# Feed-forward stage: halves over the inner dimension in place of halves over the tokens

**Profiler page.** How to read it: one execution, slowest core, us unless ns; L and a number is a source line. 1 busy time by engine, 2 the same in 40 slices (tenths; PEclk the granted TensorE clock), 3 DMA queues, 4 the chain that set the end, 5 groups by cost and what they waited for, 6 DMA issues and landing times.

```text
span 6114.7 us, 48362 instructions; the slowest of 8 cores (6085.1 to 6114.7 us)
## 1 busy us (share of the span) xinstructions
PE 4143.5 (68%) x16260; PEld 1331.6 (22%) x16260; DVE 907.8 (15%) x1428; ACT 1930.2 (32%) x2199; POOL 250.0 (4%) x470
## 2 busy tenths in 40 slices
PE   3565565456465554777777778778878878778777
PEld 1121222122122211233322323111111111111113
DVE  2212222221222132111001110000000000000002
ACT  2212222222212122000000000466656666666650
POOL 0000000000000000000000000000000000000000
PEclk7787787778677877999889998888888888888889
DMA  3633222212221211555555555200000010000006
GB/s 68 138 105 79 65 93 68 70 66 91 60 78 67 77 31 26 96 100 98 98 95 96 100 97 105 44 23 19 14 14 14 14 28 14 14 14 14 14 11 155
DMA packets 165593, 378.58 MB, mean 62 GB/s; under 512 B 76008, under 2 KB 92392, under 8 KB 153832
## 3 DMA queue, kind: packets, MB, share of 16 engines
q0 software_dynamic: 77952, 289.44, 22.1%
q1 hardware_dynamic: 87400, 86.05, 4.7%
HBM read 505.47 MB, written 58.72 MB: 92 GB/s over the span
## 4 chain that ended last, share of the span: by engine, by line
PE 61%; DVE 12%; ACT 12%; DMA 8%; issue 6%; DVEq 1%; ACTq 1%; SPq 0%; POOLq 0%; POOL 0%
PE ps_b L288 8%; PE ps_a L1139 7%; PE ps_b L1380 6%; PE ps_a L1244 6%; PE ps_a L1249 5%; PE ps_a L1354 5%; PE ps_d L1390 5%; PE ps_b L1385 4%; PE ps_d L1394 4%; DMA wffn<-dn 3%; PE ps_b L1295 3%; PE ps_a L366 2%; DVE trow L338 2%; ACT e L1374 2%; DMA xe<-xTb 2%
## 5 line engine op out<-in xcount | busy, mean ns | idle before, releaser
L1374 ACT ACTIVATE e<-ps_a,bias_sb 128x1024 bf16<-128x1024 f32 x1024 | 1140.2, 1113 | 457.2 <-PE ps_a L1359 451.4
L1244 PE MATMUL ps_a<-xn_bf,wffn 128*128 128x512 bf16 x1408 | 568.6, 404 | 277.9 <-DVE h_bf L1270 257.8
L1249 PE MATMUL ps_a<-xn_bf,wffn 128*128 128x512 bf16 x1408 | 567.4, 403 | 0.0
L327 PE MATMUL ps_d<-sq_b,mask_bf 128*1 128x512 bf16 x160 | 89.9, 562 | 701.1 <-ACT sq_b L322 571.4
L1354 PE MATMUL ps_a<-q_bf,ktb 64*128 64x512 bf16 x1024 | 415.1, 412 | 111.5 <-DVE xn_bf L1439 99.1
L1380 PE MATMUL ps_b<-e,vtb 128*128 128x512 bf16 x1024 | 403.0, 394 | 63.8 <-ACT e L1374 50.2
L1359 PE MATMUL ps_a<-q_bf,ktb 64*128 64x512 bf16 x1024 | 416.0, 413 | 0.0
L1262 ACT ACTIVATE tmp<-ps_a,gs_sb 128x512 f32<-128x512 f32 x88 | 60.5, 687 | 1110.0 <-PE ps_a L1249 1109.9
L1385 PE MATMUL ps_b<-e,vtb 128*128 128x512 bf16 x1024 | 403.9, 394 | 0.0
L1394 PE MATMUL ps_d<-e,ones_col_bf 128*1 128x512 bf16 x1024 | 402.1, 393 | 0.0
L288 PE MATMUL ps_b<-wvbuf,xnb 128*128 128x512 bf16 x1536 | 358.2, 394 | 63.5 <-ACT v_stage L305 63.5
(11 more groups left out here) (128 smaller groups left out, 3608.2 us busy)
## 6 DMA issues: line engine op xcount, KB each, us to landing
wffn<-gu POOLq DMA_DIRECT2D x176, 512.0 KB, 6.9
wvbuf<-wv_c POOLq DMA_DIRECT2D x56, 1024.0 KB, 7.2
wffn<-dn POOLq DMA_DIRECT2D x64, 704.0 KB, 8.5
wbuf<-wk_c POOLq DMA_DIRECT2D x48, 512.0 KB, 5.7
xbb<-xTb POOLq DMA_DIRECT2D x32, 512.0 KB, 9.6
kT_s<-kstage SPq DMA_DIRECT2D x64, 256.0 KB, 2.3
v_s<-v_stage SPq DMA_DIRECT2D x32, 512.0 KB, 4.5
ktb<-kT_s SPq DMA_DIRECT2D x16, 1024.0 KB, 5.1
```

What stands on the lines that cost most here:

```text
L1244: p.emit("pe", lambda E, kch=kch, par=par, tile=tile, gsl=gsl: E.matmul(t["ps_a"][:, par * 1024: par * 1024 + 512], wffn[:, gsl * 2048 + k ...
L1249: mm = lambda E, kch=kch, par=par, tile=tile, usl=usl: E.matmul(t["ps_a"][:, par * 1024 + 512: par * 1024 + 1024], wffn[:, UOFF + usl * 20 ...
L1374: ev = p.inc("act", "ac", 1, lambda E, par=par, h=h: E.activation(t["e12"][:, par * 1024:(par + 1) * 1024], ps_a[:, par * 1024:(par + 1) * ...
```

**Starting point.**

- time before, median of 2 runs: 6144.49 us (6122.7 to 6166.29)
- time of the profiled execution: 6116.21 us
- span of its slowest core: 6114.7 us
- spans of the 8 cores: 6085.1 to 6114.7 us
- TensorE busy, share of the span: 4143.5 us, 68%
- feed-forward part, first matmul to last: about 2446 to 3852 us
- matmuls in it: 4,224 of 128x128 by 128x512
- granted TensorE clock in it: 0.91 of full

**Reference program.**

```python
xn = _layernorm(x)
x = x + attn(xn, Wq, Wk, Wv, Wo, ...) + ffn(xn, gate_w, up_w, down_w, ...)

def ffn(x, gate_w, up_w, down_w, gate_s, up_s, down_s):   # hidden 2048, inner 5632
    g = einsum('th,ih->ti', x, gate_w) * gate_s
    u = einsum('th,ih->ti', x, up_w) * up_s
    hdn = silu(g) * u
    return einsum('ti,hi->th', hdn, down_w) * down_s
```

**Modification.** The two passes are now over halves of the inner dimension (22 chunks each), and each pass handles all 1,024 tokens. A gate and up chunk has 64 matmuls in place of 32, its weights come in one load of 1 MB, and SiLU, scaling and product work on 1,024 columns. Odd chunks put gate into ps_b. The wait of TensorE for the product of the chunk before stays. The down projection runs in each pass over 22 inner chunks: 44 matmuls for each of 16 output chunks, and one load for each, in a ring of two slots in place of three. In the second pass VectorE scales into tmp0 and then adds that to acc. Each weight is loaded once.

```diff
     ent2 = ctx2.enter_context
     scope_barrier(p)
     t["acc"] = ent(nc.sbuf_tensor("acc", [128, 16 * 1024], F32))
-    t["h_bf"] = ent2(nc.sbuf_tensor("h_bf", [128, ICH * 512], BF16, side="right"))
-    t["wffn"] = ent2(nc.sbuf_tensor("wffn", [128, 8448], BF16, side="right"))
+    t["h_bf"] = ent2(nc.sbuf_tensor("h_bf", [128, 22 * 1024], BF16, side="right"))
+    t["wffn"] = ent2(nc.sbuf_tensor("wffn", [128, 8192], BF16, side="right"))
     gring = Ring(p, "rg", 2, "pool")
-    uring = Ring(p, "ru", 2, "pool")
-    dring = Ring(p, "rd", 3, "pool")
+    dring = Ring(p, "rd", 2, "pool")
     wffn = t["wffn"]
-    UOFF = 4096
-    for tile in range(2):
-        gufree = {"dv": p.ct["dv"]}
+    ps_a, ps_b = t["ps_a"], t["ps_b"]
+    for ip in range(2):
+        hv_prev = p.ct["dv"]
         p.wait("dve", "pe")
         p.wait("pool", "pe")
-        for ich in range(ICH):
-            par = ich % 2
+        for il in range(22):
+            ich = ip * 22 + il
             gi, gsl, gkey = gring.load(lambda s: (lambda E, ich=ich, s=s: E.dma_start(
-                out=wffn[:, s * 2048:(s + 1) * 2048], in_=gu[ich][:, 0:2048])))
-            ui, usl, ukey = uring.load(lambda s: (lambda E, ich=ich, s=s: E.dma_start(
-                out=wffn[:, UOFF + s * 2048:UOFF + (s + 1) * 2048], in_=gu[ich][:, 2048:4096])))
-            for sem, val in gufree.items():
-                p.wait("pe", sem, val)
+                out=wffn[:, s * 4096:(s + 1) * 4096], in_=gu[ich])))
+            if il % 2 == 0:
+                gps = ps_a[:, 0:1024]
+                ups = ps_a[:, 1024:2048]
+            else:
+                gps = ps_b[:, 0:1024]
+                ups = ps_a[:, 0:1024]
+            p.wait("pe", "dv", hv_prev)
             p.wait("pe", *gkey)
-            p.wait("pe", *ukey)
             for kch in range(KCH):
-                p.emit("pe", lambda E, kch=kch, par=par, tile=tile, gsl=gsl: E.matmul(
-                    t["ps_a"][:, par * 1024: par * 1024 + 512],
-                    wffn[:, gsl * 2048 + kch * 128: gsl * 2048 + (kch + 1) * 128],
-                    t["xn_bf"][:, kch * 1024 + tile * 512: kch * 1024 + (tile + 1) * 512],
-                    start=(kch == 0), stop=(kch == KCH - 1)))
-                mm = lambda E, kch=kch, par=par, tile=tile, usl=usl: E.matmul(
-                    t["ps_a"][:, par * 1024 + 512: par * 1024 + 1024],
-                    wffn[:, UOFF + usl * 2048 + kch * 128: UOFF + usl * 2048 + (kch + 1) * 128],
-                    t["xn_bf"][:, kch * 1024 + tile * 512: kch * 1024 + (tile + 1) * 512],
-                    start=(kch == 0), stop=(kch == KCH - 1))
-                if kch == KCH - 1:
-                    gv = p.inc("pe", "pe", 1, mm)
-                else:
+                for tile in range(2):
+                    mm = lambda E, kch=kch, tile=tile, gsl=gsl, gps=gps: E.matmul(
+                        gps[:, tile * 512:(tile + 1) * 512],
+                        wffn[:, gsl * 4096 + kch * 128: gsl * 4096 + (kch + 1) * 128],
+                        t["xn_bf"][:, kch * 1024 + tile * 512: kch * 1024 + (tile + 1) * 512],
+                        start=(kch == 0), stop=(kch == KCH - 1))
                     p.emit("pe", mm)
+            if il % 2 == 1:
+                p.wait("pe", "ac")
+            for kch in range(KCH):
+                for tile in range(2):
+                    mm = lambda E, kch=kch, tile=tile, gsl=gsl, ups=ups: E.matmul(
+                        ups[:, tile * 512:(tile + 1) * 512],
+                        wffn[:, gsl * 4096 + 2048 + kch * 128: gsl * 4096 + 2048 + (kch + 1) * 128],
+                        t["xn_bf"][:, kch * 1024 + tile * 512: kch * 1024 + (tile + 1) * 512],
+                        start=(kch == 0), stop=(kch == KCH - 1))
+                    if kch == KCH - 1 and tile == 1:
+                        gv = p.inc("pe", "pe", 1, mm)
+                    else:
+                        p.emit("pe", mm)
             gring.consumed(gi, "pe")
-            uring.consumed(ui, "pe")
             p.wait("act", "pe", gv)
             p.wait("act", "dv")
-            p.inc("act", "ac", 1, lambda E, par=par, ich=ich: E.activation(
-                t["tmp1"][:, 512:1024],
-                t["ps_a"][:, par * 1024: par * 1024 + 512],
-                AF.Silu, scale=t["gs_sb"][:, ich:ich + 1]))
+            p.inc("act", "ac", 1, lambda E, ich=ich, gps=gps: E.activation(
+                t["tmp1"][:, 0:1024], gps[:], AF.Silu, scale=t["gs_sb"][:, ich:ich + 1]))
             p.wait("dve", "ac")
-            p.inc("dve", "dv", 1, lambda E, par=par, ich=ich: E.tensor_scalar(
-                t["tmp0"][:, 0:512], t["ps_a"][:, par * 1024 + 512: par * 1024 + 1024],
+            p.inc("dve", "dv", 1, lambda E, ich=ich, ups=ups: E.tensor_scalar(
+                t["tmp0"][:, 0:1024], ups[:],
                 t["us_sb"][:, ich:ich + 1], 0.0, ALU.mult, ALU.add))
-            p.inc("dve", "dv", 1, lambda E, par=par, ich=ich: E.tensor_tensor(
-                t["h_bf"][:, ich * 512:(ich + 1) * 512], t["tmp0"][:, 0:512],
-                t["tmp1"][:, 512:1024], ALU.mult))
-            gufree = {"dv": p.ct["dv"]}
+            hv = p.inc("dve", "dv", 1, lambda E, il=il: E.tensor_tensor(
+                t["h_bf"][:, il * 1024:(il + 1) * 1024], t["tmp0"][:, 0:1024],
+                t["tmp1"][:, 0:1024], ALU.mult))
+            hv_prev = hv
         dfree = [{"dv": p.ct["dv"]}, {"dv": p.ct["dv"]}]
         p.wait("pool", "pe")
         for hch in range(16):
             par = hch % 2
-            d0, s0, k0 = dring.load(lambda s: (lambda E, hch=hch, s=s: E.dma_start(
-                out=wffn[:, s * 2816:(s + 1) * 2816], in_=dn[hch][:, 0:2816])))
-            d1, s1, k1 = dring.load(lambda s: (lambda E, hch=hch, s=s: E.dma_start(
-                out=wffn[:, s * 2816:(s + 1) * 2816], in_=dn[hch][:, 2816:5632])))
+            di, dsl, dkey = dring.load(lambda s: (lambda E, hch=hch, ip=ip, s=s: E.dma_start(
+                out=wffn[:, s * 2816:(s + 1) * 2816], in_=dn[hch][:, ip * 2816:(ip + 1) * 2816])))
             for sem, val in dfree[par].items():
                 p.wait("pe", sem, val)
             if hch == 0:
-                p.wait("pe", "dv", gufree["dv"])
-            p.wait("pe", *k0)
-            for ich in range(22):
-                p.emit("pe", lambda E, ich=ich, par=par, s0=s0: E.matmul(
-                    t["ps_b"][:, par * 512:(par + 1) * 512],
-                    wffn[:, s0 * 2816 + ich * 128: s0 * 2816 + (ich + 1) * 128],
-                    t["h_bf"][:, ich * 512:(ich + 1) * 512],
-                    start=(ich == 0), stop=False))
-            p.wait("pe", *k1)
-            for ich in range(22, ICH):
-                mm = lambda E, ich=ich, par=par, s1=s1: E.matmul(
-                    t["ps_b"][:, par * 512:(par + 1) * 512],
-                    wffn[:, s1 * 2816 + (ich - 22) * 128: s1 * 2816 + (ich - 21) * 128],
-                    t["h_bf"][:, ich * 512:(ich + 1) * 512],
-                    start=False, stop=(ich == ICH - 1))
-                if ich == ICH - 1:
-                    dv_ = p.inc("pe", "pe", 1, mm)
-                else:
-                    p.emit("pe", mm)
-            dring.consumed(d0, "pe")
-            dring.consumed(d1, "pe")
+                p.wait("pe", "dv")
+            p.wait("pe", *dkey)
+            for il in range(22):
+                for tile in range(2):
+                    mm = lambda E, il=il, tile=tile, par=par, dsl=dsl: E.matmul(
+                        ps_b[:, par * 512:(par + 1) * 512] if False else
+                        t["ps_a"][:, par * 1024 + tile * 512: par * 1024 + (tile + 1) * 512],
+                        wffn[:, dsl * 2816 + il * 128: dsl * 2816 + (il + 1) * 128],
+                        t["h_bf"][:, il * 1024 + tile * 512: il * 1024 + (tile + 1) * 512],
+                        start=(il == 0), stop=(il == 21))
+                    if il == 21 and tile == 1:
+                        dv_ = p.inc("pe", "pe", 1, mm)
+                    else:
+                        p.emit("pe", mm)
+            dring.consumed(di, "pe")
             p.wait("dve", "pe", dv_)
-            p.inc("dve", "dv", 1, lambda E, hch=hch, par=par, tile=tile: E.tensor_scalar(
-                t["acc"][:, hch * 1024 + tile * 512: hch * 1024 + (tile + 1) * 512],
-                t["ps_b"][:, par * 512:(par + 1) * 512],
-                t["ds_sb"][:, hch:hch + 1], 0.0, ALU.mult, ALU.add))
-            dfree[par] = {"dv": p.ct["dv"]}
+            if ip == 0:
+                fv = p.inc("dve", "dv", 1, lambda E, hch=hch, par=par: E.tensor_scalar(
+                    t["acc"][:, hch * 1024:(hch + 1) * 1024],
+                    t["ps_a"][:, par * 1024:(par + 1) * 1024],
+                    t["ds_sb"][:, hch:hch + 1], 0.0, ALU.mult, ALU.add))
+            else:
+                p.inc("dve", "dv", 1, lambda E, hch=hch, par=par: E.tensor_scalar(
+                    t["tmp0"][:, 0:1024], t["ps_a"][:, par * 1024:(par + 1) * 1024],
```

(6 more changed lines are left out.)

**Predicted.** TensorE was taken to set the pace in the feed-forward part, its gaps being what could be won. 132 us less at unchanged clock, minus 37 us given back, made 95 us: 6144 - 95 = 6049 us, range 5985 to 6120.

**After the run.** Faster: a run takes 3.0% less time than it did.

| | before | after |
|---|---|---|
| median of all runs | 6136.15 us (10 runs, 6105.23 to 6437.55) | 5993.33 us (11 runs, 5936.42 to 6307.64) |
| time of the profiled execution | 6116.21 us | 5937.44 us |
| span of its slowest core | 6114.7 us (core 1) | 5935.9 us (core 7) |
| ratio, after to before | | 0.9702, 95% interval 0.9652 to 0.9753 |

The medians hold some executions in which one die ran at a lower clock than the other, and the ratio leaves those out. 0.9702 of 6144.49 us is 5961 us. The change made the kernel 3.0% faster, clearly more than the 95 us (1.5%) that the prediction gave.

The account below looks back on a forecast made before the run.

Parts of the forecast that it names:

- Gate and up stops: Before gate and up chunks: TensorE's waits for the chain fall from 257.8 us to 189 us, 69 us less.
- Waits for second down loads: In the down projection: about 65 of the 79.6 us that TensorE waits for each chunk's second weight load go.
- The longer last eviction: At the very end, behind the down projection's matmuls: the second eviction instruction adds about 2 us.
- Clock in gate and up: In gate and up: with shorter gaps the granted clock moves from 0.93 toward 0.85, giving back an estimated 37 us.
- Clock in down: In the down stretch: granted clock 0.85 before the change; the sum has no term for a change of it.
- The failed step: In the feed-forward part: gate and up, with more gaps, got clock 0.93, down, with fewer, 0.85; shorter gaps lower it.
- The named way to no gain: In gate and up and down: matmuls keep passing per 0.335 and 0.325 us whatever the gaps; no gain, about 6140 us.

**Why the prediction was right or wrong.**

The prediction was 6049 us, 95 us less than 6144, with a range of 5985 to 6120. The measured ratio of 0.9702 (0.9652 to 0.9753) is 183 us less, or 5961 us: faster, as forecast, but by nearly twice as much, and below the range. A gain of over 2% had been given a chance of 0.26. The main cause of the outcome is that TensorE no longer stops for down weights. The two down stretches fell from 458.8 to 323.4 us, 135 of the 181 us that the feed-forward part lost. They fell in two parts: 82 us of waiting (95.4 to 13.7), and 54 us because the matmuls behind the waits had run at half clock. When each down chunk of the changed kernel loaded its weights twice again, 123 of the 135 us came back (446.9 us). When the kernel before skipped one of its two down loads and used the other twice, with its order of matmuls and its PSUM layout as they were, its down stretches fell to the same 323 us.

Term by term, predicted against measured:

- Gate and up stops: 69 us less by a chain of 4.5 us that runs half as often. Measured 72 us less (257.8 to 185.3) with stops of 4.37 us. Right. The estimated durations of 1.1, 1.3 and 1.2 us came out as 1.114, 1.283 and 1.225.
- Waits for second down loads: 65 of 79.6 us to go. All 79.6 us went, since a load of 704 KB landed in a median of 6.1 us (8.5 before) behind 44 matmuls of some 9.5 us. 15 us undersized.
- The longer last eviction: 2 us more. From the last down matmul to the first of the attention it was 12.4 us before and 14.3 after. Right.
- Clock in gate and up: 37 us given back. Measured 28 us (TensorE's matmul time 679.6 to 707.5 us). Near in size by luck: the 37 us had no working, and the reason was wrong, since it was not the smaller idle time that cost the clock. The half clock came behind all 42 stops of 4.4 us and more, where it had come behind 25 of 85 stops of 3.0 us.
- Clock in down: put at nothing in the sum, that is, 0.85 kept. Measured 0.97 and 54 us less. This is the step that failed.

The failed step is one belief about the clock: that the down stretch was granted 0.85 because it had fewer gaps than gate and up (0.93), so that less idle time would cost clock. The runs show the opposite. With the stops between gate and up chunks removed as well, TensorE was busy for 305.97 of 306.00 us at clock 0.99, and the kernel's ratio fell to 0.9243. With 15 stops of 3.05 us put into a down pass without any more DMA traffic, the clock fell from 0.97 to 0.85. The prediction compared the two kinds of stretch of the kernel before by how often TensorE stopped in them, when the half clock sets in behind a single stop. Most of the 30 waits for second down loads had it behind them, and the profile of the kernel before already showed it in the mean durations: 468 ns for the matmuls right behind those waits, and 389 ns for the others. A change that removes such waits therefore wins the wait and the slow matmuls behind it. A change that lengthens a stop from 3.0 to 4.4 us, as this one does in gate and up, loses some of what it wins there, for that same reason.

The named way to no gain, that matmuls pass at a fixed 0.325 to 0.335 us whatever the gaps, was refuted: down passed one per 0.23 us after the change (161.8 us for 704), and gate and up without stops one per 0.217 us (306.0 us for 1,408).

**What to carry to other kernels.**

Price a stop of TensorE as the idle time plus the slow matmuls behind it: compare the mean duration of the matmul line that follows the stop with that of its neighbours. Where the same weights serve several tiles of tokens, hold the tiles together in one pass; half the bytes for the same matmuls took both the waits for second loads and the half clock behind them out of the down projection. When a chain on other engines is only made longer and rarer, look next at whether TensorE has to wait for it at all: with a third PSUM region in the rotation the stops of 4.4 us went entirely and the ratio fell from 0.970 to 0.924.

**What the runs showed of the hardware that was not expected.**

The length of a stop alone does not say whether it costs the clock. Below the stops are counted one by one, on core 1 of the kernel before, core 7 of the changed kernel and core 0 where stops were put in. Slow means that the matmuls up to the next stop took at least 0.5 us more than at full clock:

| stops | followed by slow matmuls |
|---|---|
| 1.7 us, put between down chunks of the changed kernel | 0 of 15 |
| 1.9 to 2.4 us, for second down loads in the kernel before | 12 of 18 |
| 3.0 us, between gate and up chunks of the kernel before | 25 of 85 |
| 3.05 us, put between down chunks of the changed kernel | 14 of 15 |
| 4.4 us and more, between gate and up chunks of the changed kernel | 42 of 42 |

The price follows. The stops of 3.05 us cost about 2 us of matmul time each (30 us over 15), those of 4.4 us about 2.3 us each (94.8 us over 42), and those of 3.0 us in the kernel before only about 0.8 us each (679.6 against 612.7 us over 86). Waits for down loads in the kernel before cost about 1.8 us each (54 us over 30), though 20 of the 30 were shorter than 3.0 us. What besides the length decides was not settled.

All eight cores were granted nearly the whole clock under dense work. In the profiled execution of the kernel without stops between gate and up chunks they stood at 0.98 to 1.00 there, and the five cores that were timed passed 2,816 gate and up matmuls in 621 to 622 us each. The Trainium skill, "TensorE: Matmul & The Clock Gate", section "Seeing it yourself", says that a limiter takes a die to 13/16 of the clock once three of its cores run dense matmuls, and that this depends on the data. By that the 612.7 us of matmuls would have been an estimated 743 us (612.7 times 0.985, divided by 13/16). Here the measurement decides, and this profile shows no such limit. The weights of these matmuls are -1, 0 and 1, and whether other data would meet the limit is not shown.
